# A semaphore layer that leaves out implied waits, TensorE's waits for itself and unawaited increments, in a two-layer attention and FFN kernel

### What does this kernel compute?

```python
x = x + _layernorm(_L0_attn_ref(_layernorm(x), Wqkv_w, Wqkv_b, out_w, out_b))  # causal linear attention, 16 heads of 64
x = x + _layernorm(_L0_ffn_ref(_layernorm(x), ...))  # two layers: windowed attention (8 heads, window 512), gated FFN 1024 -> 2 x 2730 -> 1024
x = x + _layernorm(_L1_attn_ref(_layernorm(x), Wq, Wk, Wv))  # chunked attention, 16 heads, chunk 64 and the one before
x = x + _layernorm(_L1_ffn_ref(_layernorm(x), ...))  # 1024 x 1024 and gated low-rank terms

# _L0_attn_ref, the part whose heads are regrouped
scores = jnp.einsum('bhld,bhmd->bhlm', q, k)
y = jnp.einsum('bhlm,bhmd->bhld', scores * causal, v)
```

### Which lines change?

`finalize` is rewritten. It walks all operations in one order (level, then place in the record), which is the same order on each engine as before. For each engine it keeps what is known to be done on every engine and DMA channel; each operation carries what was known when it was issued, and waiting for it passes that on. A dependency that is already known gets no wait. TensorE's dependencies on its own earlier matmuls get none at all; the other engines still wait for themselves. Several waits of one operation for the same semaphore become one. Only operations that somebody waits for increment their engine's semaphore. In the first attention the four groups of four heads are no longer heads 0 to 3, 4 to 7 and so on, but the even or the odd heads of each half: a group reads q and k from one half of the partitions and writes one bank of `PS_O`, and the copy to `o_tok` puts the heads back in order.

```diff
@@ -105,7 +105,7 @@
         for e in ENGINES:
             self.fence[e] = self.op(e, lambda en: en.nop(), waits=lasts)
 
-    def finalize(self):
+    def _ordered(self):
         n = len(self.ops)
         level = [0] * n
         for i, o in enumerate(self.ops):
@@ -114,39 +114,74 @@
                 if level[d] >= lv:
                     lv = level[d] + 1
             level[i] = lv
-        order = {e: [] for e in ENGINES}
-        for i, o in enumerate(self.ops):
-            order[o["eng"]].append(i)
-        for e in ENGINES:
-            order[e].sort(key=lambda i: (level[i], i))
+        return sorted(range(n), key=lambda i: (level[i], i))
+
+    def finalize(self):
+        n = len(self.ops)
+        total = self._ordered()
+        place = [0] * n
+        filled = {}
+        lane = [None] * n
+        for i in total:
+            o = self.ops[i]
+            ln = o["eng"] if o["ch"] is None else "c_" + o["ch"]
+            lane[i] = ln
+            filled[ln] = filled.get(ln, 0) + 1
+            place[i] = filled[ln]
+        known = {e: {} for e in ENGINES}
+        after = [None] * n
+        need = [()] * n
+        awaited = [False] * n
+        for i in total:
+            o = self.ops[i]
+            e = o["eng"]
+            kn = known[e]
+            wants = []
+            for d in sorted(o["deps"], key=lambda d: -place[d]):
+                ln = lane[d]
+                if ln == e and e == "tensor":
+                    continue
+                if kn.get(ln, 0) >= place[d]:
+                    continue
+                wants.append(d)
+                awaited[d] = True
+                for q, v in after[d].items():
+                    if kn.get(q, 0) < v:
+                        kn[q] = v
+            need[i] = wants
+            mark = dict(kn)
+            mark[lane[i]] = place[i]
+            if o["ch"] is None:
+                mark[e] = place[i]
+            after[i] = mark
         semname = [None] * n
         semval = [0] * n
-        chan_count = {}
-        for e in ENGINES:
-            pos = 0
-            for i in order[e]:
-                o = self.ops[i]
-                if o["ch"] is not None:
-                    c = "c_" + o["ch"]
-                    chan_count[c] = chan_count.get(c, 0) + 16
-                    semname[i], semval[i] = c, chan_count[c]
-                else:
-                    pos += 1
-                    semname[i] = self.esem[e]
-                    semval[i] = pos
+        count = {}
+        for i in total:
+            o = self.ops[i]
+            if o["ch"] is not None:
+                c = lane[i]
+                count[c] = count.get(c, 0) + 16
+                semname[i], semval[i] = c, count[c]
+            elif awaited[i]:
+                c = self.esem[o["eng"]]
+                count[c] = count.get(c, 0) + 1
+                semname[i], semval[i] = c, count[c]
         sems = sorted(set(x for x in semname if x))
         queues = {e: [] for e in ENGINES}
-        for e in ENGINES:
-            water = {}
-            for i in order[e]:
-                o = self.ops[i]
-                for d in sorted(o["deps"], key=lambda d: semval[d]):
-                    s, v = semname[d], semval[d]
-                    if water.get(s, 0) >= v:
-                        continue
-                    water[s] = v
-                    queues[e].append(
-                        lambda en, s=s, v=v: en.wait_ge(self.semh[s], v))
+        for i in total:
+            o = self.ops[i]
+            e = o["eng"]
+            top = {}
+            for d in need[i]:
+                s = semname[d]
+                top[s] = max(top.get(s, 0), semval[d])
+            for s, v in top.items():
+                queues[e].append(
+                    lambda en, s=s, v=v: en.wait_ge(self.semh[s], v))
+            if semname[i] is None:
+                queues[e].append(lambda en, o=o: o["fn"](en))
+            else:
                 inc = 16 if o["ch"] is not None else 1
                 queues[e].append(
                     lambda en, o=o, s=semname[i], inc=inc:
@@ -512,7 +547,7 @@
                 for g in range(4):
                     psr = g % 2
                     for hh in range(4):
-                        h = g * 4 + hh
+                        h = (g // 2) * 8 + 2 * hh + g % 2
                         p, b = h // 2, (h % 2) * 64
                         k.op("tensor", lambda e, p=p, b=b, hh=hh, psr=psr,
                              ii=ii: e.matmul(
@@ -528,9 +563,9 @@
                         op=ALU.mult),
                         reads=[("PSS", psr), "causalT"], writes=["sT"])
                     for hh in range(4):
-                        h = g * 4 + hh
+                        h = (g // 2) * 8 + 2 * hh + g % 2
                         p, b = h // 2, (h % 2) * 64
-                        bank, col = h // 8, (h % 8) * 64
+                        bank, col = h % 2, (h // 2) * 64
                         k.op("tensor", lambda e, h=h, hh=hh, bank=bank, col=col,
                              ii=ii: e.matmul(
                             PS_O[:, bank, col:col + 64], sT_m[:, hh, :],
@@ -561,7 +596,9 @@
 
                 for bank in range(2):
                     k.op("scalar", lambda e, bank=bank: e.activation(
-                        o_tok[:, bank * 512:(bank + 1) * 512], PS_O[:, bank, :],
+                        o_tok[:].rearrange("p (c r d) -> p c r d", r=2, d=64)
+                        [:, :, bank, :],
+                        PS_O[:, bank, :].rearrange("p (c d) -> p c d", d=64),
                         AF.Identity, bias=0.0, scale=1.0),
                         reads=[("PSO", bank)], writes=["otok"])
                 transpose_128(
```

### What did one profiled run look like?

How to read it: one execution, slowest core, us unless ns; L and a number is a source line. 1 busy time by engine, 2 the same in 40 slices (tenths; PEclk the granted TensorE clock), 3 DMA queues, 4 the chain that set the end, 5 groups by cost and what they waited for, 6 DMA issues and landing times.

```text
span 11245.3 us, 105145 instructions; the slowest of 8 cores (11164.9 to 11245.3 us)
## 1 busy us (share of the span) xinstructions
PE 5516.8 (49%) x22064; PEld 2181.2 (19%) x22064; DVE 3156.7 (28%) x6070; ACT 1577.2 (14%) x3276; POOL 410.5 (4%) x627
## 2 busy tenths in 40 slices
PE   0366666652555453555555524555444452555533
PEld 0122222221222221122111212222111120122211
DVE  0022222223554543011111024444111102344323
ACT  0001100011222221000000001221000001233222
POOL 1100000000000000000000000000000000000000
PEclk6566666656556555788776655555777765656656
DMA  7732222221000001333232320000333235211121
GB/s 137 124 54 34 38 34 36 36 50 24 19 25 19 16 8 31 82 80 71 69 74 71 83 55 17 18 19 12 75 74 74 71 87 141 31 27 27 23 53 58
DMA packets 989949, 584.17 MB, mean 52 GB/s; under 512 B 808530, under 2 KB 915922, under 8 KB 989136
## 3 DMA queue, kind: packets, MB, share of 16 engines
q1 hardware_dynamic: 699696, 399.94, 13.4%
q0 software_dynamic: 289696, 177.51, 10.4%
HBM read 547.17 MB, written 128.97 MB: 60 GB/s over the span
## 4 chain that ended last, share of the span: by engine, by line
PE 38%; DMA 29%; DVE 12%; issue 12%; ACT 8%; SPq 1%; DVEq 0%; ACTq 0%; POOL 0%; POOLq 0%; PEldq 0%
DMA A2W<-XW 6%; DMA w_buf<-w_st 5%; PE PS_MM L1041 4%; PE PS_S L1047 3%; DMA wqk_buf<-w_st 3%; DMA wqk_buf<-w_l0a_qkvT 3%; PE PS_T L399 3%; DMA w1g_buf<-w_st 3%; ACT PTA L761 2%; DVE PTA L755 2%; DMA w1g_buf<-w_ffn_w 2%; PE PS_MM L574 2%; PE PS_MM L1159 2%; PE PS_T L771 2%; PE PS_MM L1076 2%
## 5 line engine op out<-in xcount | busy, mean ns | idle before, releaser
L1047 PE MATMUL PS_S<-xhT,w1g_buf 128*128 128x512 bf16 (+2 forms) x2112 | 845.9, 408 | 281.5 <-DMA w1g_buf<-w_st 280.7
L1041 PE MATMUL PS_MM<-xhT,wqk_buf 128*128 128x512 bf16 (+2 forms) x2112 | 832.0, 403 | 163.1 <-DMA wqk_buf<-w_st 133.0
L1011 PE MATMUL PS_T<-identb_s,o_tok 128*128 128x128 bf16 x336 | 88.7, 264 | 974.6 <-DVE o_tok L1007 866.3
L1058 DVE SCALAR_TENSOR_TENSOR PTA<-PS_MM,b1a_col,junk 128x512 bf16<-128x512 f32 (+2 forms) x264 | 180.5, 684 | 1373.2 <-PE PS_MM L1041 1093.8
L771 PE MATMUL PS_T<-identb_s,PTA 128*128 128x128 bf16 x1680 | 465.0, 277 | 160.2 <-ACT PTA L761 97.5
L1076 PE MATMUL PS_MM<-w_buf,PTA 128*128 128x512 bf16 x968 | 342.9, 429 | 385.3 <-DMA w_buf<-w_st 353.0
L779 PE MATMUL PS_O<-v_blk,EXT 128*128 128x64 bf16 x1680 | 366.2, 218 | 301.9 <-DVE EXT L775 261.6
L454 PE MATMUL PS_S<-xhT,wqk_buf 128*128 128x512 bf16 (+1 forms) x576 | 215.2, 505 | 511.4 <-DMA wqk_buf<-w_l0a_qkvT 511.3
L761 ACT ACTIVATE PTA<-PTA,stat 128x640 bf16<-128x640 f32 x336 | 278.0, 827 | 1155.1 <-PE PS_T L771 858.1
L399 PE MATMUL PS_T<-identb_s,o_tok 128*128 128x128 bf16 x528 | 143.2, 271 | 483.9 <-ACT o_tok L1140 247.6
L399 PE MATMUL PS_T<-identb_s,a_tile 128*128 128x128 bf16 x488 | 128.9, 264 | 505.6 <-DVE a_tile L946 241.8
(11 more groups left out here) (264 smaller groups left out, 8944.2 us busy)
## 6 DMA issues: line engine op xcount, KB each, us to landing
wqk_buf<-w_st SPq DMA_DIRECT2D x252, 256.0 KB, 3.7
w1g_buf<-w_st SPq DMA_DIRECT2D x252, 256.0 KB, 3.7
w_buf<-w_st SPq DMA_DIRECT2D x504, 128.0 KB, 2.0
wqk_buf<-w_l0a_qkvT POOLq DMA_DIRECT2D x144, 256.0 KB, 5.2
XW<-x_d SPq DMA_DIRECT2D x67, 512.0 KB, 3.8
x_d<-XW POOLq DMA_DIRECT2D x66, 512.0 KB, 2.9
w1g_buf<-w_ffn_w POOLq DMA_DIRECT2D x96, 227.5 KB, 4.4
w_st<-w1g_buf SPq DMA_DIRECT2D x96, 227.5 KB, 3.3
```

Source lines behind the costliest of these rows:

```text
L1041: bcol=bcol, pa=pa: e.matmul(pa[0:wdt, 0:bcol], w1a_buf[:, wr, d, 0:wdt], hTf[:, d, 0:bcol], start=(d == 0), stop=(d == 7)),
L1047: bcol=bcol, pg=pg: e.matmul(pg[0:wdt, 0:bcol], w1g_buf[:, wr, d, 0:wdt], hTf[:, d, 0:bcol], start=(d == 0), stop=(d == 7)),
```

### How long did it take before?

| | |
|---|---|
| time, median of 3 runs | 11292.18 us (11267.76 to 11300.62) |
| span of the profiled execution, slowest core | 11245.3 us |
| spans of the 8 cores | 11164.9 to 11245.3 us |
| mean granted TensorE clock of the cores | 0.640 to 0.647 |
| TensorE matmul busy | 5516.8 us (49%), 22064 instructions |
| TensorE weight load busy | 2181.2 us (19%), 22064 |
| VectorE busy | 3156.7 us (28%), 6070 |
| ScalarE busy | 1577.2 us (14%), 3276 |
| GpSimd busy | 410.5 us (4%), 627 |
| all instructions of the core | 105145 |
| HBM traffic | 60 GB/s over the span |

### What was expected?

On the chain that ended last it saw TensorE at 38% (4270 of 11245 us), transfers 29%, "issue" 12%. Savings of 320 + 170 + 450 = 940 us gave 10350 us, range 9750 to 10900.

### Did it help?

The edit saved 5.6% of the run time.

The changed kernel takes 10643.62 us (median of 4 runs, 10602.52 to 10717.19) against 11286.96 us before; the ratio is 0.9435 (0.9397 to 0.9473), 643 us less. Lines after it are 35 to 37 higher: 399 became 434, 761 became 798, 1011 became 1048, 1047 became 1084.

What follows compares the result with a forecast made beforehand.

Steps and rivals of the forecast that it cites:

- Transposes in a row: Line 1011 and o_tok, a_tile, xhT, hT transposes: 0.41 to 0.15 us each, about 2040, 60% on the path, 320 us saved.
- The alternating FFN chains: First FFN matmuls, two accumulation chains alternating: the awaited matmul is two back, so little gain expected from dropped waits.
- Windowed attention: From a head's S matmul to the next exp: 0.5 us off 1.84 us, 8 heads of 42 tiles, 170 us saved.
- Shorter queues: All engines' queues, fewer waits and increments: a third of the chain's 1350 us "issue" share, 450 us saved.
- The way to the other side: Shorter matmul bursts lower TensorE's granted clock, PE's share stretches by 430 us, about 11350 us; slower given 0.02.

### Why was the prediction right in direction and range, and its gain nearly half again too large?

It said 10350 us (9750 to 10900), by a sum of 320 us for transposes, 170 us for windowed attention and 450 us for shorter queues; the time was 10643.62 us, 643 us less than before instead of 940.

**Main cause.** TensorE's waits for its own earlier matmuls. Put back alone, they take the changed kernel from a ratio to the kernel before of 0.9435 to 0.9855: 4.2% of the 5.65%, 474 us. Dropped alone (with the regrouped heads), they bring 4.6%. For the most part they cost the drain, the time until the awaited matmul has ended and its increment has arrived, and not the instruction: 18551 waits in the same places that are already met cost 0.8%.

**Transposes in a row: right, in part by luck.** The forecast took 0.41 us down to 0.15 and counted 60% of 2040 on the path, 320 us. Measured, they went to 0.107 us, and the waits of the transposes put back alone cost 3.3%, 370 us, of which some 50 lie in the windowed attention's steps below. Two parts of the estimate were off and cancelled. On core 3 only 1347 steps of before were drains of this kind (0.395 to 0.43 us between transposes with the same tiles), because the first of a group follows no other and many interleave with another chain. And more of the saving reached the end: the steps between transposes in a row added up to 597 us before and 137 after, 460 us, of which at most the 370 came back, up to four fifths instead of 60%.

**The alternating FFN chains: right.** The forecast expected little where two chains alternate and the awaited matmul is two back. On the median of the 8 cores the first FFN stage went from 2093.5 to 2043.5 us, 2.4%, against 6.6% in the first windowed attention. With the transposes' waits alone put back it took 2074 us, with all of TensorE's put back 2066: those of the alternating chains show no cost. The matmul between has mostly 512 columns there, and the commonest step between the two chains is 0.22 us in both kernels.

**Windowed attention: the step whose reasoning failed.** The forecast took 0.5 us off the 1.84 us from a head's S matmul (queries by keys) to the next exp, for all 336 heads, 170 us. Measured over the 294 steps from exp to exp within a tile on core 3, the sum went from 1131.4 to 1074.3 us: 57 us, 0.2 us a head. It had left out what stands between a transpose and the next one, whose wait names it. With an S and a PV matmul (exps by values) between them, the next starts 0.599 us after, in both kernels (median of 466): the wait cost nothing. With only a PV matmul of 64 columns between them, 0.415 us became 0.160 (median of 854). The 1.84 us were read from a head of the kind that has three S matmuls in this stretch; it takes 1.89 us after. The more common kind, with two, went from 1.88 to 1.66 us. At the head's start the first two transposes came closer by 0.28 us too, but 0.21 of it went into TensorE's wait for VectorE's mask add, 0.56 us instead of 0.35. With the transposes' waits put back the sum was 1125.5 us, so nearly all of the 57 us are the transposes'. The two windowed stages as a whole became 236 us shorter (medians of the 8 cores), so most of their gain lies outside these steps; 167 of the 236 go when the transposes' waits alone are put back.

**Shorter queues: the term that was mis-sized most.** It was put at a third of the chain's "issue" share, 450 us, with no row that priced a wait. Measured, leaving out the implied waits of all engines brings 1.45% with TensorE's waits for itself in place and 1.0% without them, 164 or 116 us. Issuing TensorE's own waits cost 86 us more, which are part of the 474 above, so about 200 to 250 us in all. The increments, which the same sentence counted, show no cost (0.945 with all of them, 0.9435 without), and nor do the regrouped heads (1.0018 alone), as forecast.

**The sum as measured** goes by what each undoing gave: transposes' waits for themselves 370 us, TensorE's other waits for itself 0.9855 - 0.9763 = 0.9%, 104 us, the rest, put down to implied waits, 164 us. That this makes up the gain is no check, since each undoing is measured from the one before; the three are uncertain by some 53, 43 and 30 us. The forecast had 490 us for TensorE's waits for itself where 474 were measured, but that is luck: the windowed term was too large by more than 100 us, and the other waits, which it left out, made up for it. Its error of 300 us is that of the queues. Which of the implied waits carry their part was not settled. The second attention shows them best (medians of the 8 cores: 1316 us before, 1266 with TensorE's waits for itself put back into the changed kernel, 1272 with only these dropped, 1223 after): 50 us by either way.

**The way to the other side did not come.** A lower granted clock was to stretch TensorE's share; the cores show 0.643 to 0.652 against 0.640 to 0.647, and the windowed attention 0.58 both times. Its 11350 us did not follow from its terms either: 430 us of stretch against a gain of 940 make 10780. DMA waits gave back about 60 us in the two attentions, a tenth of the gain; the range had allowed for half.

### What carries over to other kernels?

Look at what stands between a matmul and the earlier one that its engine's wait for itself names. A transpose of 128 columns that waited for another started about 0.41 us after it, at the lower clock. So the wait cost 0.31 us where nothing stood between them, 0.25 us where one matmul of 64 columns did, and nothing where two matmuls did; between the long matmuls of the FFN's alternating chains it showed no cost either. Drop such waits on TensorE first; thinning out waits that are already met is worth some nanoseconds each, and fewer increments nothing that shows. Price a wait before counting it: a third of a chain's "issue" share said 450 us where 164 to 250 were measured.

### What did the runs show of the hardware?

The step from start to start of independent transposes of 128 columns is 0.107 us at a granted clock of 0.50, the lower level of 1.2 GHz, weight loads included: 128 columns at that rate and nothing on top, though each transpose brings its own 128-column load, of about 0.1 us. The Trainium skill, page "TensorE: Matmul & The Clock Gate", section "Step-by-step: what each phase is for", says that the next tile's weights load while this one's matmul runs; this trace agrees, since the loads add nothing to the 0.107 us. With a wait for the transpose before, each starts 0.413 us after it at the same clock, though one is drawn 0.264 us long.

A wait that is already met costs TensorE about 5 ns on average over 18551 of them (86 us, uncertain by some 55), and about 0.02 us between transposes in a row (0.107 to 0.126).

An increment on every instruction costs nothing that can be measured here: with all increments back the ratio is 0.945 against 0.9435, a difference uncertain by 0.5%. The Trainium skill, page "TensorE: Matmul & The Clock Gate", section "The cost: per-tile semaphore tail", says that increments on completion serialize, at about 26 ns each, for matmuls packed into one array. The transposes in rows of this kernel fill the array, and no run here times packed matmuls by themselves.
